# Expert rows accumulated into the output by scatters, in place of a combine stage

## The diff under test

`X` (x plus attention) is stored to `out` graph by graph in the graph stage, six graphs behind the loads, on SyncE's queue. The rows' destination number is now that of the token in `out`, the same for both experts of a token. The expert tiles scatter into `out` itself with an add at the destination (`compute_op=ALU.add`). As two tiles can hold the same token, the first scatter of a tile waits until all four of the tile ahead have landed; that of tile 0 waits for all 32 stores of `X`. `expert_out`, its reloads, the two adds per piece and the last stores are gone.

```diff
-SKIP = TOK * K
+SKIP = TOK
+BACK = 6
 ...
+    out_rows = out.rearrange("g n d -> (g n) d")
 ...
             def load_graph(g, c):
                 load_adj(g, c % 2)
                 if not isinstance(g, int) or g >= 1 and g + 1 < G:
                     load_x(g + 1, (c + 1) % 2)
+                if not isinstance(g, int) or g >= BACK:
+                    store_x1(g - BACK)
+
+            def store_x1(g):
+                ready(sp, "x1_ready", g)
+                sp.dma_start(out_tiles[:, bass.ds(g * T, T), :], X[:, bass.ds(g * T, T), :]).then_inc(s["stored"], 16)
 ...
             for g in range(G - 2, G):
                 load_graph(g, g)
+            for g in range(G - BACK, G):
+                store_x1(g)
 ...
             for b in range(RING):
                 sp.wait_ge(tile_out[b], 16 * Q * len(range(b, SLOTS, RING)))
-            for c in range(NCH):
-                sp.dma_start(ybuf[c], y_tiles[:, c * CH * K * D:(c + 1) * CH * K * D]).then_inc(y_in[c], 16)
 ...
             for b in range(RB):
-                m = pool.iota(rows[:, b, :, :, D + 1].bitcast(I32), pattern=[[K, T], [1, K]], base=b * T * K,
-                              channel_multiplier=TILES * K, allow_small_or_imprecise_dtypes=True)
+                m = pool.iota(rows[:, b, :, :, D + 1].bitcast(I32), pattern=[[P, T], [0, K]], base=b * N,
+                              channel_multiplier=1, allow_small_or_imprecise_dtypes=True)
 ...
                 b = i % RING
                 ready(pool, "y_scaled", i)
+                if i == 0:
+                    pool.wait_ge(s["stored"], 16 * G)
+                else:
+                    pool.wait_ge(tile_out[(i - 1) % RING], ((i - 1) // RING + 1) * 16 * Q)
                 alone(pool)
                 for q in range(Q):
                     pool.indirect_dma_start(
-                        ytok, bass.IndirectOffsetOnAxis(ap=xt[:, b, q, D + 1:D + 2].bitcast(I32), axis=0),
-                        ys[:, i % YRING, q, :], None, bounds_check=SKIP - 1, oob_is_err=False
+                        out_rows, bass.IndirectOffsetOnAxis(ap=xt[:, b, q, D + 1:D + 2].bitcast(I32), axis=0),
+                        ys[:, i % YRING, q, :], None, bounds_check=SKIP - 1, oob_is_err=False, compute_op=ALU.add
                         ).then_inc(tile_out[b], 16)
 ...
-            for c in range(NCH):
-                act.wait_ge(s["second_add"], c + 1)
-                act.dma_start(out_tiles[:, c * CH:(c + 1) * CH, :], X[:, c * CH:(c + 1) * CH, :]).then_inc(s["stored"], 16)
-            act.wait_ge(s["stored"], 16 * NCH)
 ...
-            for c in range(NCH):
-                xc = X[:, c * CH:(c + 1) * CH, :]
-                yc = ybuf[c].rearrange("p (n k d) -> p n k d", k=K, d=D)
-                dve.wait_ge(y_in[c], 16)
-                dve.tensor_tensor(xc, xc, yc[:, :, 0, :], ALU.add).then_inc(s["first_add"], 1)
-                dve.wait_ge(s["first_add"], c + 1)
-                dve.tensor_tensor(xc, xc, yc[:, :, 1, :], ALU.add).then_inc(s["second_add"], 1)
```

More of the change, by code:

```diff
@@ L41 @@
 YRING = 3
-CH = 8
-NCH = TILES // CH
+BACK = 6
 SEMAPHORES = """
@@ L57 @@
     bias_ps bias_sb xt_ps xt_hi xt_lo up_ps gelu_done g_hi g_lo down_ps yt_sb y_ps y_scaled
-    first_add second_add stored passed_pool passed_dve
+    stored passed_pool passed_dve
 """.split()
@@ L63, in build @@
     xs = nc.dram_tensor("routed_rows", (XS_ROWS, ROW), F32, kind="Internal").ap()
-    ytok = nc.dram_tensor("expert_out", (K * TOK, D), F32, kind="Internal").ap()
     x_tiles = x.rearrange("g (t p) d -> p (g t) d", p=P)
@@ L68, in build @@
     W2_chunks = W2.rearrange("e (c p) d -> p (e c) d", p=P)
-    y_tiles = ytok.rearrange("(p n k) d -> p (n k d)", k=K, p=P)
+    out_rows = out.rearrange("g n d -> (g n) d")
     with ExitStack() as ctx:
@@ L83, in build @@
         w2_in = [ctx.enter_context(nc.semaphore(f"w2_in{i}")) for i in range(2)]
-        y_in = [ctx.enter_context(nc.semaphore(f"y_in{i}")) for i in range(NCH)]
         bank = [ctx.enter_context(nc.psum_tensor(f"bank{i}", [P, 512], F32)) for i in range(8)]
@@ L159, in part @@
                 f"p ({' '.join(names)}) -> p {' '.join(names)}", **dict(zip(names, shape)))
-        ybuf = [f.bitcast(F32)[:, c * CH * K * D:(c + 1) * CH * K * D] for f in (W1f, W2f) for c in range(NCH // 2)]
         xt = part(RING, Q, ROW)
@@ L969, in number_rows @@
                     to = rows[:, r:r + 2, :, :, D + 1].bitcast(I32).rearrange("p g t k -> p (g t k)")
-                    dve.tensor_scalar(to, to, float(RB * T * K), None, ALU.add).then_inc(s["rows_numbered"], 2)
+                    dve.tensor_scalar(to, to, float(RB * N), None, ALU.add).then_inc(s["rows_numbered"], 2)
             def place(g, r, step):
```

## The program it belongs to

```python
# x: (32, 256, 128) f32, adj: (32, 256, 256); 8 experts, hidden width 512, top 2
def _L0_gnn_ref(x, adj_matrix, W, a):
    h = jnp.einsum('bni,io->bno', x, W)
    src = h @ a[:d, 0]
    dst = h @ a[d:, 0]
    e = src[:, :, None] + dst[:, None, :]
    e = jnp.where(e >= 0, e, LRELU_SLOPE * e)
    attention = jax.nn.softmax(jnp.where(adj_matrix > 0, e, NEG_INF), axis=2)
    return jnp.einsum('bij,bjd->bid', attention, h)

def _L0_ffn_ref(x, Wg, bg, W1, b1, W2, b2):
    xf = x.reshape(-1, D)
    top_w, top_i = jax.lax.top_k(xf @ Wg + bg, 2)
    top_w = jax.nn.softmax(top_w, axis=-1)
    w_dense = jnp.sum(jax.nn.one_hot(top_i, E) * top_w[..., None], axis=1)
    out = jnp.zeros_like(xf)
    for e in range(E):
        h = jax.nn.gelu(xf @ W1[e] + b1[e], approximate=False)
        out = out + w_dense[:, e:e + 1] * (h @ W2[e] + b2[e])
    return out.reshape(B, L, D)

x = x + _L0_gnn_ref(_layernorm(x, axis=-1), adj, ...)
x = x + _L0_ffn_ref(_layernorm(x, axis=-1), ...)
```

## The kernel as it stood

| | |
|---|---|
| Time, median of 2 runs | 528.34 us (527.25 to 529.42) |
| Profiled execution: its time / its span | 527.41 us / 525.7 us |
| Mean granted TensorE clock | 0.92 of full speed |
| PE / DVE / ACT / POOL busy | 77% / 77% / 62% / 66% of the span |
| Stretch 300 to 350 us: PE / DVE / ACT / POOL busy | 49.90 / 41.29 / 31.23 / 37.28 us of 50 |
| Same stretch: DMA share, moved | 0.72, 247 GB/s |
| Last slice of 25.7 us (500 to 525.7): PE / DVE / POOL busy | 0 / 14.83 / 0 us |
| Rows sent by software DMA (both kinds of scatter) | 9088 packets, 16.94 MB |

### Profiler output for the unedited kernel

How to read it: one execution, slowest core, us unless ns; L and a number is a source line. 1 busy time by engine, 2 the same in 40 slices (tenths; PEclk the granted TensorE clock), 3 DMA queues, 4 the chain that set the end, 5 groups by cost and what they waited for, 6 DMA issues and landing times.

```text
span 525.7 us, 9765 instructions
## 1 busy us (share of the span) xinstructions
PE 407.1 (77%) x2315; PEld 332.3 (63%) x2315; DVE 406.6 (77%) x1400; ACT 324.4 (62%) x757; POOL 344.4 (66%) x341
## 2 busy tenths in 40 slices
PE   1678787778587787399999999999999999993000
PEld 0466666666466575278888888888888888872000
DVE  2678999899689996668888888888888888881392
ACT  2899998789689984156666666666665555551000
POOL 4544577667747776777777767777777777777100
PEclk9998999899889997589999999999999999998555
DMA  6742333433423494835888867776666777630699
GB/s 194 219 137 60 114 119 109 141 106 108 112 86 111 126 165 107 299 126 202 281 284 288 294 239 248 255 238 233 243 230 241 242 250 250 248 117 0 246 413 299
DMA packets 66932, 102.25 MB, mean 195 GB/s; under 512 B 9159, under 2 KB 45685, under 8 KB 65856
## 3 DMA queue, kind: packets, MB, share of 16 engines
q1 hardware_dynamic: 38816, 41.74, 27.0%
q10 hardware_dynamic: 18976, 43.00, 22.9%
q0 software_dynamic: 9088, 16.94, 10.3%
HBM read 35.64 MB, written 26.93 MB: 119 GB/s over the span
## 4 chain that ended last, share of the span: by engine, by line
POOL 29%; issue 22%; DMA 6%; DVE 3%; PE 1%; POOLq 1%; ACT 1%; SPq 1%; DVEq 0%; ACTq 0%
POOL expert_out L466 24%; POOL routed_rows L451 4%; DMA W2hl<-expert_out 4%; DMA expert_out<-Wstage 1%; DMA Wstage<-routed_rows 1%; POOLq L466 1%; SPq L378 1%; PE bank L525 0%; PE bank L506 0%; DVE relu_sb L890 0%; ACT Wstage L780 0%; POOLq L71 0%; DVE X L1152 0%; DVE X L1154 0%; DVE topi L933 0%
## 5 line engine op out<-in xcount | busy, mean ns | idle before, releaser
L466 POOL DMA_INDIRECT expert_out<-Wstage x156 | 187.9, 1205 | 59.3 <-issue 57.4
L451 POOL DMA_INDIRECT routed_rows<-rows,slot x128 | 131.4, 1027 | 58.2 <-issue 37.0
L780 ACT ACTIVATE Wstage<-bank,bT 128x512 f32<-128x512 f32 x156 | 104.6, 687 | 2.1 <-DVE gTl L1124 1.3
L1124 DVE TENSOR_TENSOR gTl<-Wstage,gTh 128x1024 fp32r<-128x1024 f32 x78 | 96.5, 1238 | 2.7
L786 ACT ACTIVATE Wstage<-bank,bT 128x512 f32<-128x512 f32 x39 | 26.9, 689 | 98.8 <-PE bank L643 98.8
L1122 DVE CAST gTh<-Wstage 128x1024 fp32r<-128x1024 f32 x78 | 63.3, 811 | 23.7 <-ACT Wstage L780 23.7
L622 PE MATMUL bank<-xTh,W1now 128*128 128x512 f32 x156 | 65.0, 417 | 0.0
L641 PE MATMUL bank<-gTh,W2now 128*128 128x512 f32 x156 | 64.7, 415 | 0.0
L624 PE MATMUL bank<-xTh,W1now 128*128 128x512 f32 x156 | 61.5, 394 | 0.0
L643 PE MATMUL bank<-gTh,W2now 128*128 128x512 f32 x156 | 61.4, 393 | 0.0
L623 PE MATMUL bank<-xTl,W1now 128*128 128x512 f32 x156 | 61.2, 392 | 0.0
(11 more groups left out here) (144 smaller groups left out, 877.6 us busy)
## 6 DMA issues: line engine op xcount, KB each, us to landing
W1now<-W1hl ACTq DMA_DIRECT2D x37, 512.0 KB, 3.7
W2now<-W2hl ACTq DMA_DIRECT2D x37, 512.0 KB, 3.4
Wstage<-routed_rows SPq DMA_DIRECT2D x39, 260.0 KB, 3.3
adj_sb<-in_adj_dram SPq DMA_DIRECT2D x32, 256.0 KB, 3.0
X<-in_x_dram SPq DMA_DIRECT2D x32, 128.0 KB
Wstage<-in_L_ffn_W_dram SPq DMA_DIRECT2D x16, 256.0 KB, 4.3
W1hl<-expert_out SPq DMA_DIRECT2D x4, 1024.0 KB, 8.0
W2hl<-expert_out SPq DMA_DIRECT2D x4, 1024.0 KB, 16.4
```

The lines of the kernel that those rows point to most:

```text
L451: pool.indirect_dma_start(xs, bass.IndirectOffsetOnAxis(ap=slot[:, b, t, k:k + 1], axis=0), rows[:, b, t, k, :], None).then_inc(rows_sent[ ...
L466: pool.indirect_dma_start(ytok, bass.IndirectOffsetOnAxis(ap=xt[:, b, q, D + 1:D + 2].bitcast(I32), axis=0), ys[:, i % YRING, q, :], None, ...
L780: nc.scalar.activation(g_sb[:, c, :], U[c][:], ACT.Gelu, bias=bT[:, bass.ds(e * C + c, 1)]).then_inc(s["gelu_done"], 1)
L1124: dve.tensor_tensor(gTl[:, b, c, :], g_sb[:, c, :], gTh[:, b, c, :].bitcast(F32), ALU.subtract).then_inc(s["g_lo"], 1)
```

## A guess before measuring

GpSimd was taken to set the expert stage's pace without slack: 525.7 us, less a 35.6 us tail, plus 114 us of waits and 2 us of stores, gives 606 us of span, 608 us as timed, range 565 to 665 us.

## On the chip

Run time went up by 24.8%.

| | before | after |
|---|---|---|
| Time, median of 2 runs | 528.34 us (527.25 to 529.42) | 662.15 us (661.39 to 662.91) |
| Ratio, 95% interval | | 1.248 (1.241 to 1.256) |
| Profiled execution: its span | 525.7 us | 659.7 us |
| PE / DVE / ACT / POOL busy in 300 to 350 us, of 50 | 49.90 / 41.29 / 31.23 / 37.28 us | 37.42 / 25.69 / 20.16 / 33.12 us |

The account below looks back on a forecast made before the run.

Parts of the forecast that it names:

- The sum: Whole kernel: 525.7 - 35.6 + 114 + 2 = 606 us of span, 608 us as timed.
- the tail: After the last scatter lands at 490.1 us: reloads, adds and stores up to 525.7 us; 35.6 us goes away.
- the start of the stage: Stores of x plus attention run during the graph stage and may delay its end by 1 to 2 us.
- the wait between tiles: Expert stage: each tile's first scatter waits for the tile ahead's landings; 3.0 us a tile, 114 us in all.
- the add at the destination: Expert stage, each hand-over: the read and add at the destination, which no row shows, put at 0.8 us.
- the landing: Expert stage: each of 38 hand-overs costs 0.9 to 3.0 us, some 2.0 us in the mean, beyond the earlier 1.29 us.
- the restart: Expert stage, each hand-over: GpSimd starting again after its wait, put at 0.5 us.
- given back: Expert stage: part of the 1.1 us a tile of disturbed issue falls into the wait, say 0.3 us.
- The row that misled: Start of last scatter to its landing: 4.28 us in the middle of the stage, 2.14 us with quiet DMA engines.
- The strongest way to the other side: Expert stage: landings stay 2.14 us, add free, all 1.1 us given back; about 495 us; faster by over 2%: 0.04.
- the 1.1 us: Expert stage before the change: longer scatters and gaps per tile, beyond 5.2 us for four undisturbed scatters, of 6.32 us.

## Afterwards

### Why the forecast side was right and its sum too small

The forecast was a slower kernel, 608 us, with a range up to 665; it measured 662.15 us. The direction held: GpSimd had next to no slack in the expert stage, so that nearly all that was put between its scatters came out in the time. The sum was 54 us short: 40 us in the expert stage (153.7 us more where the forecast had 114), 11 us at its start and 3 us in the tail. One cost it did not have (the issue of a scatter with add) and one it had far too small (the start of the stage); the wait between tiles it had too large.

**The range held the time in part by luck.** No term of the sum stood for the dearer issue. Had the sum's own terms been sized as they measured, 1.38 us a tile for the wait and 0.33 us for the add at the destination instead of 3.0 us together, it would have been 49 us lower, 559 us (an estimate from these figures). The wait priced too high hid about half of the cost that was missing.

**The main cause** is that a tile of the expert stage takes GpSimd 10.35 us instead of 6.36, in 38 steps 151 us. Two costs make it up: the wait for the landing of the tile ahead, alone worth 1.39 us a tile, and the dearer issue of a scatter with add, alone worth 1.80 us and 2.60 us on top of the wait. Each was tried by itself on the kernel before:

| | no add | add |
|---|---|---|
| no wait between tiles | 6.36 us a tile, 528.34 us | 8.16 us a tile, 597.74 us |
| wait for the tile ahead | 7.75 us a tile, 581.55 us (as changed, but with plain writes: 7.74 us, 562.94 us) | 10.35 us a tile, 662.15 us (as changed, so without the combine stage) |

**The missed step: a scatter that adds is dearer to issue.** The sum priced the add only at the destination (0.8 us a tile) and let each scatter cost GpSimd what a plain one does. With the add alone, and no tile waiting for another, GpSimd's time for an undisturbed scatter (one that nothing lengthens) was 1.56 us instead of 0.98, and the tile 1.80 us longer. Four times 0.58 is 2.3 us; 0.29 us of it took up slack that GpSimd had between tiles, and fewer scatters were disturbed. A scatter that starts after all before it have landed takes 1.56 us too, so it is not held up by those ahead of it. With the wait in place the add is worth more: the changed kernel with plain writes took 562.94 us, 99 us less than with adds. The packets of GpSimd's queue show what changed beside it. First the changed kernel, then the same with plain writes (queue: packets, MB, share of 16 engines):

```profile
q0 software_dynamic: 26560, 16.96, 19.3%
```

```profile
q0 software_dynamic: 9088, 16.94, 9.5%
```

The bytes are the same and the packets are 17,472 more, 112 more for each of the 156 scatters of 128 rows. The Trainium skill, "DMA: Bandwidth & Descriptors", section "SWDGE vs HWDGE vs iDMA", says that the descriptors of a DMA issued from GpSimd are computed in software on GpSimd's own cores. That would tie the longer issue to the finer packets. It agrees with the two numbers rising together, but no run here varied the number of packets by itself, so it is argued and not shown.

**Who set the pace before.** The forecast took GpSimd for the engine without slack. In the kernel before that was TensorE: in each stretch of 50 us from 250 to 450 us it was busy for 49.90 to 50.00 us, at a granted clock of 1.00. GpSimd waited a little for it. In 33 of 39 tiles its first scatter started 0.85 to 0.88 us after VectorE had scaled the tile, the same delay as in the one hand-over where the page names VectorE. The kernel before, that hand-over and an ordinary one, VectorE's scaling and then GpSimd's scatter:

```profile
305.26 0.68 DVE L1132 TENSOR_TENSOR Wstage<-bank,Wstage 128x512 f32<-128x512 f32 x1
306.80 1.86 POOL L466 DMA_INDIRECT expert_out<-Wstage  x1 [1.87 <-DVE Wstage L1132]
...
337.17 0.68 DVE L1132 TENSOR_TENSOR Wstage<-bank,Wstage 128x512 f32<-128x512 f32 x1
338.71 0.98 POOL L466 DMA_INDIRECT expert_out<-Wstage  x1 [0.58 <-issue]
```

The slack was small: the gap is 0.59 us in the mean, and 0.30 us where GpSimd is behind, so 0.29 us a tile, 11 us in all. With the add or the wait the scaled tile is ready 3 us or more before its first scatter from the second tile on, and GpSimd alone sets the pace.

**The wait: right in kind, too large in size.** The forecast took 2.0 us for the landing, 0.5 us for the restart and 0.8 us for the add at the destination, 3.3 us a tile, and 0.3 us given back; no row showed the 0.5 and the 0.8. With the wait alone the gap ahead of a tile's first scatter grew from 0.59 to 2.35 us, that is by 1.76, and 0.38 us came back in less disturbed scatters, so a tile cost 1.39 us more and the kernel 581.55 us. The restart is some 0.8 us of it (an estimate: the shortest gap is 1.94 us, and the last scatter landed 1.16 us after GpSimd was done with it). In the changed kernel the gap is 2.68 us, 0.33 us longer and not 0.8. Even that is not shown to be the add at the destination: the shortest gap, 1.99 us, and the last landing, some 1.1 us after its issue, are nearly as with plain writes. The row that misled was a landing of 4.28 us in the middle of the stage. That was one case, and a disturbed one: GpSimd's next scatter came 2.28 us after the start of that one and not the 1.29 us that the forecast took off, so even there the landing stood for 2.0 us and not 3.0. The Trainium skill, "DMA: Bandwidth & Descriptors", section "Anatomy of one DMA — SWDGE (gpsimd) path", puts the fixed cost of such a DMA at about 2.0 us and says that most of it is the confirmation of the last write; the 2.14 us from the start of the last plain scatter to its landing, in the kernel before and with the wait alone, agree with that size.

**Both together cost more than their sum.** 1.39 and 1.80 us make 3.19, and the changed kernel has 3.99 us a tile. Read from the gaps and the scatters, the 0.80 us between them is this: the add alone had used up GpSimd's slack of 0.29 us a tile (a gap of 0.30 instead of 0.59), and behind a wait there is none to use; the gap is 0.33 us longer than with the wait alone; and the wait gives back 0.20 us in the scatters instead of 0.38.

**The start: 12.9 us late instead of 1 to 2.** The forecast saw the stores of `X` as traffic and overlooked their place in SyncE's order. They wait for the end of the graph stage, and seven stores of blank rows and then the weights of the first tile stood behind them, so the first expert scatter came at 255.16 us instead of 242.28. Those weights were issued 6.8 us later than with the blank rows first, and landed in 13.5 us instead of 6.4. With the blank rows stored ahead of the last six stores of `X`, it came at 241.75 us and the kernel took 648.88 us, 13.3 us less. The traffic itself cost nothing that shows: with twice the bytes stored, in the kernel with the add alone, the stage began at 239.66 us.

**The tail: 32.5 us saved instead of 35.6.** From the end of the last scatter to the end of the span it is now 4.3 us, where it was 36.8. The last landing and the end of the program remain.

**The strongest way to the other side**, waits that hide themselves and 495 us, did not come about: the give-back of disturbed scatters was 0.38 us a tile at most, where all of the 1.1 us was needed, and even the shortest of the 38 gaps is 1.94 us.

### What to carry to other kernels

An accumulating scatter has two prices: its own issue (here 1.56 instead of 0.98 us of GpSimd for 128 rows of 512 bytes) and the full landing that must lie between scatters that can touch the same row (here a gap of 2.35 to 2.68 us instead of 0.59). Multiply the first by the number of scatters and the second by the number of hand-overs before setting them against a combine stage that is paid once (here 36.8 us at the end, against 154 us in the expert stage). Not tried here: two tiles of the same expert cannot hold the same token, since its two copies go to two experts, so a wait is needed only where the expert changes, and that is known only at run time. A store that waits for the end of a stage holds up everything issued behind it on its queue, so what does not depend on that stage goes ahead of it.

### What the runs showed of the hardware

- The issue of a scatter with add costs 0.58 us more of GpSimd than a plain one of the same rows, whether or not any tile waits (shortest 1.55 against 0.98 us), and its queue shows 112 packets more for each.
- A scatter that starts while VectorE subtracts one SBUF tile from another is held up until that is done. In the changed kernel 30 scatters start so, and each ends 1.42 to 1.51 us after the end of the subtraction, whatever its start; they take up to 2.52 us. This one meets nothing else of VectorE (its timeline, then POOL's):

```profile
339.71 1.23 DVE L1126 TENSOR_TENSOR gTl<-Wstage,gTh 128x1024 fp32r<-128x1024 f32 x1
```

```profile
339.96 2.42 POOL L473 DMA_INDIRECT out_dram<-Wstage  x1 [2.66 <-issue]
```

  With the wait alone and plain writes, the 22 that start with over 0.2 us of a subtraction left end 0.84 to 0.87 us after it. In the kernel before, 16 scatters that start 0.03 us or less behind a subtraction's start still take 0.98 us, so what starts together does not wait.
- A cast of VectorE counts for less. In the changed kernel one lies under a long scatter (timeline of POOL, then of DVE):

```profile
408.32 2.38 POOL L473 DMA_INDIRECT out_dram<-Wstage  x1 [0.30 <-issue]
```

```profile
409.71 0.91 DVE L1124 CAST gTh<-Wstage 128x1024 fp32r<-128x1024 f32 x1
```

  The cast, 0.69 us elsewhere, is longer, and the two end within 0.1 us of each other. The Trainium skill, "SBUF — State Buffer", section "Who interferes with whom", says that a cast of VectorE can run in a mode that takes a pair of ports which it shares with GpSimd, and that only one of the two can hold the pair at a time. The trace agrees for the cast in this place. The scatter's length is not the cast's doing: it started within the subtraction ahead, ended 1.50 us after it, and 24 of the 112 scatters of 1.55 to 1.61 us overlap a cast as well. No run here took the casts or the subtractions away.
